# PSUM banks dealt in TensorE's order, ten groups in flight, and turns placed by given shares, in a graph network of four layers on one core

## The chip, the cores and the metric

The kernel runs on 1 core of one Trainium2 chip. The metric is the device time of one execution in microseconds; lower is better.

## The reference

The input is a table x of 100,000 nodes with 128 features (fp32), 25,000 edges (src, dst, sorted by dst), a feature row and a weight per edge. Four graph layers follow each other, each with a residual and a layer norm:

```
x = layernorm(x + L0(x))   # messages relu([x_src, x_dst, e] W1) W2, summed by dst; two-matrix update; its own layer norm
x = layernorm(x + L1(x))   # two SAGE convolutions: mean over a node's edges @ W_l + h @ W_r
x = layernorm(x + L2(x))   # two GCN layers with self loops
x = layernorm(x + L3(x))   # batch norm over all nodes, attention scores per edge, softmax by src, weighted sum
```

All products are fp32. At most 25,000 nodes are the end of an edge as dst and as many as src; for all others the layers are the same chain of small products without a sum over edges.

## The kernel before, in words

**Groups.** All work is cut into groups of 512 rows, held as a tile of 128 partitions x 512 fp32: 196 dense groups (all nodes, as if no edge ended there) and 49 groups of edges. A dense group is loaded as four 64 KB quarters in pieces of 128 bytes, transposed on VectorE (L1084), taken through 12 products of 128x512 on TensorE (L533: upd_h, xc, upd_o, var0, mix, var1, sage_h, sage_o, var2, gcn_h, gcn_o, var3), with ScalarE and VectorE steps between them, and stored. An edge group gathers the rows of its sources by four indirect DMAs on GpSimd (L505), transposes them on TensorE (L521), sums them by a scan on VectorE (L1426, L1222 in the message stage), and goes through one to three products and transposes.

**Streams and lanes.** A kind of group is a stream (`dense_stream` L978, `message_stream` L1127, `edge_stream` L1258, `rank_stream` L774, `hist_stream` L707, `src_found_stream` L674). A stream has slots; slot b works on groups b, b + slots, b + 2 slots and so on, with tiles of its own and a lane of semaphores. Before the change each slot of a stream with products also has one PSUM bank of its own (`banks[b]`), in which all its products land one after the other.

**Sweeps.** `sweep` (L596) runs some streams together; a block of small vector operations stands between two sweeps. They are:

| sweep | edge groups (slots) | dense groups (slots) | small stream (slots) |
|---|---|---|---|
| source, L1637 | 49 source groups (7) | none | slot_of, hist of the low digit (7 each) |
| message, L1642 | 49 (4) | 52 (4) | src_found (4) |
| edge 1, L1686 | 49 (3) | 68 (4) | rank (3), four `hot` steps |
| edge 2, L1711 | 49 (4) | 39 (3) | hist (4), two `count` steps |
| edge 3, L1716 | 49 (4) | 37 (3) | rank (4), two `hot` steps |
| edge 4, L1765 | 49 (7) | none | none; it also scatters to the output |
| attention, L1794 | 49 (7) | none | none |

The small streams sort the edges by src in two passes (hist counts digits, rank finds places and scatters records by four indirect DMAs, L510); src_found gathers one number per edge. Each has 49 groups.

**The order.** Each stream has a chain: its steps in order with an engine and a time each (L1114 for dense). `timetable` (L77) places a step of slot b at (times before it)/(whole chain) + b/slots, as a part of a round; `run_turns` (L96) writes every engine's instructions in the order of these places, round after round:

```python
                place = at / whole + b / s.slots
                if who == engine:
                    order.append((place % 1.0, int(place), n, b, m, s, step))
```

So the order is fixed when the program is built, each engine waits at its next turn whatever else is ready, and a slot's chain takes one round, in which every slot of every stream has one group. A stream with more rounds than the others goes on alone. The rounds in which all streams have a group stand in a loop; the first and the last ones are unrolled. SyncE issues all plain loads and stores in the same manner; a load waits until the slot's stores of the round before have landed.

Of the kernel before, what the change touches and what calls it, by code (L numbers as in the profile page):

```python
# [9 lines left out]

# [14 lines left out]
J = 4  # L25
GR = P * J
# [6 lines left out]
class Lane:  # L33


    KINDS = ("pe_done", "act_done", "dve_done", "pool_done", "loaded", "listed", "gathered", "scattered", "stored")

# [27 lines left out]
class Stream:  # L65
# [4 lines left out]
    def __init__(self, lanes, groups, chain, run, steps):  # L70
        self.slots, self.groups, self.chain, self.run, self.steps = len(lanes), groups, chain, run, steps

    def iters(self, b):
        return -(-(self.groups - b) // self.slots)


def timetable(engine, streams):  # L77
# [15 lines left out]
    return [(back, s, b, step) for _, back, _, b, _, s, step in order]  # L93


def run_turns(eng, engine, streams):  # L96
# [13 lines left out]
    if table and full > 2:  # L110
        with eng.Fori(1, full) as i:
            iteration(i)
    for i in range(max(1, full) if full > 2 else 1, whole + 1):
        iteration(i)
# [36 lines left out]
def build(nc, x, src, dst, edge_attr, edge_weight, w, out):  # L151
# [15 lines left out]
    with ctx:  # L167
# [36 lines left out]
        src_out_idx = dram("src_out_idx", [EP], I32)  # L204

        lanes = [Lane(sem, n, Lane.KINDS if n <= BANKS else Lane.INDEX_KINDS) for n in range(14)]
# [389 lines left out]
        def sweep(*streams):  # L596

            with nc.Block() as block:
# [379 lines left out]
        def dense_stream(part, lanes, banks, start, groups):  # L978

            slots = len(lanes)  # L980
            xr, xT, xc, hT, z, inv, rank_of = tiles(part, f"dense{start}_", slots, "xr", "xT", "xc", "hT", "z", "inv", "slot")
            rank_of = [t[:].bitcast(I32) for t in rank_of]
            PE = Steps(lanes, "pe_done", ["upd_h", "xc", "upd_o", "var0", "mix", "var1", "sage_h", "sage_o", "var2",
                                          "gcn_h", "gcn_o", "var3"])
            AC = Steps(lanes, "act_done", ["upd_h", "xc", "sq0", "inv0", "sq1", "inv1", "sage_h", "sq2", "inv2",
                                           "gcn_h", "sq3", "inv3", "inv34", "x3_squares"])
            DV = Steps(lanes, "dve_done", ["xT", "z0", "y0", "z1", "x1", "z2", "x2", "z3", "kept", "x4", "out", "x3"])
            LD = Steps(lanes, "loaded", [f"x{q}" for q in range(QUARTERS)] + ["slot"], 16)
            ST = Steps(lanes, "stored", [f"out{q}" for q in range(QUARTERS)], 16)
# [14 lines left out]
            def free(sp, k, b):  # L1004
                wait_alone(sp, *ST.all(k, b))
                wait_alone(sp, *DV.all(k, b))

            def sp_part(sp, step, k, b):
                row = row_of(k, b)
                if step == "load":  # L1010
                    if not is_first(k):
                        free(sp, k - 1, b)
                    for q in range(QUARTERS):
                        sp.dma_start(quarter(xr[b], q), dram_quarter(x, row, q)).then_inc(LD.sem[b], 16)
                    sp.dma_start(rank_of[b], slot_of[bass.ds(row, GR), :].rearrange("n a -> (n a)").partition_broadcast(P))\
                      .then_inc(LD.sem[b], 16)
                elif step == "out":
# [5 lines left out]
            def pe_part(pe, step, k, b):  # L1023
                bank = banks[b]
# [3 lines left out]
                elif step == "xc":  # L1028
                    pe.wait_ge(*AC.done("upd_h", k, b))
                    ins = features(bank, (centre, xT[b]))  # L1030
                elif step == "upd_o":
                    pe.wait_ge(*AC.done("xc", k, b))
# [16 lines left out]
                elif step == "gcn_o":  # L1049
                    pe.wait_ge(*AC.done("gcn_h", k, b))  # L1050
                    ins = features(bank, (W["gcn2"], hT[b]))
                ins.then_inc(PE.sem[b], 1)

            def act_part(act, step, k, b):
                bank = banks[b]
                if step == "xc":
# [24 lines left out]
            def dve_part(dve, step, k, b):  # L1081
# [6 lines left out]
                elif step in ("z0", "z1", "z2", "z3"):  # L1088
# [4 lines left out]
                    ins = nc.vector.scalar_tensor_tensor(out=z[b][:], in0=banks[b][:], scalar=centred_col[:, bias:bias + 1],  # L1093
# [12 lines left out]
                elif step == "x3":  # L1106
# [7 lines left out]
            chain = [("sp", "load", 3), ("dve", "xT", .9), ("pe", "upd_h", 1), ("act", "upd_h", .9),  # L1114
                     ("pe", "xc", 1), ("act", "xc", .9), ("pe", "upd_o", 1), ("dve", "z0", .9), ("act", "sq0", .9),
# [6 lines left out]
                     ("dve", "out", .9), ("sp", "out", 0), ("dve", "x3", .9), ("act", "x3_squares", 3)]  # L1122
            return Stream(lanes, groups, chain, {"sp": sp_part, "pe": pe_part, "act": act_part, "dve": dve_part, "free": free},
                          (PE, AC, DV, ST, LD))


        def message_stream(part, lanes, banks):  # L1127
# [50 lines left out]
            def pe_part(pe, step, k, b):  # L1178
                bank = banks[b]
# [3 lines left out]
                elif step == "eT":  # L1183
                    pe.wait_ge(*LD.all(k, b))
                    pe.wait_ge(*AC.done("tT", k, b))
# [18 lines left out]
            def act_part(act, step, k, b):  # L1204
# [10 lines left out]
                nc.scalar.activation(target[b][:], banks[b][:], func, **more).then_inc(AC.sem[b], 1)  # L1215

            def dve_part(dve, step, k, b):
# [6 lines left out]
                elif step == "z0":  # L1224
                    dve.wait_ge(*PE.done("upd_rows", k, b))
                    ins = nc.vector.tensor_tensor(z[b][:], banks[b][:], tr[b][:], ALU.add)
# [12 lines left out]
                elif step == "ln0_x":  # L1239
# [6 lines left out]
                     ("pe", "tT", .5), ("act", "tT", .7), ("pe", "eT", .5), ("act", "eT", .7), ("pe", "msg_h", 3),  # L1246
# [7 lines left out]
            return Stream(lanes, EG, chain, {"sp": sp_part, "pool": pool_part, "pe": pe_part, "act": act_part,  # L1254
                                             "dve": dve_part, "free": free}, (PE, AC, DV, PO, LD, IX, GA, ST))


        def edge_stream(part, lanes, banks, stage):  # L1258
# [88 lines left out]
            def pe_part(pe, step, k, b):  # L1347
                bank = banks[b]
# [33 lines left out]
            def act_part(act, step, k, b):  # L1382
                if step in ("tT", "h", "rows"):
                    act.wait_ge(*PE.done(step, k, b))
                    if step == "tT":
                        ins = nc.scalar.activation(tT[b][:], banks[b][:], ACT.Copy)
                    elif step == "h":
                        ins = nc.scalar.activation(yT[b][:], banks[b][:], ACT.Relu,
                                                   bias=colb["gcn_b1" if gcn else "sage_b1"][:])
                    else:  # L1390
                        ins = nc.scalar.activation(y[b][:], banks[b][:], ACT.Copy)
                elif step == "o":
                    act.wait_ge(*PE.done("o", k, b))
                    bias = 2 if gcn else 1
                    ins = nc.scalar.activation(sr[b][:], banks[b][:], ACT.Identity, bias=centred_col[:, bias:bias + 1])  # L1395
# [18 lines left out]
            def dve_part(dve, step, k, b):  # L1414
                if step == "weighted":
                    dve.wait_ge(*LD.all(k, b))
                    dve.wait_ge(*PE.done("sT", k, b))
                    ins = nc.vector.tensor_tensor(v[b][:], banks[b][:], weight[b][:], ALU.mult)
                elif step == "agg":
# [6 lines left out]
                    ins = nc.vector.tensor_tensor_scan(agg[b][:], mask[b][:], (v[b] if gcn else banks[b])[:],  # L1426
                                                       agg[b - 1][:, GR - 1:GR], ALU.mult, ALU.add)
                elif step == "self":
# [3 lines left out]
                    ins = nc.vector.tensor_tensor(v[b][:], banks[b][:], agg[b][:], ALU.add)  # L1432
# [9 lines left out]
                elif step == "z":  # L1442
                    dve.wait_ge(*PE.done("o_rows", k, b))
                    ins = nc.vector.tensor_tensor(z[b][:], banks[b][:], res[b][:], ALU.add)
# [10 lines left out]
                elif step == "sums":  # L1455
                    dve.wait_ge(*PE.done("sums", k, b))
                    ins = nc.vector.tensor_tensor(bn_part[b][:], bn_part[b][:], banks[b][:, 0:2], ALU.add)
# [3 lines left out]
            chain += [("dve", "weighted", .9)] if gcn else []  # L1461
            chain += [("dve", "agg", 1.5), ("pe", "tT", .5)]
            chain += [("dve", "self", .9), ("dve", "scaled", .8)] if gcn else [("act", "tT", .5), ("dve", "mean", .8)]
# [4 lines left out]
            else:  # L1468
# [6 lines left out]
            return Stream(lanes, EG, chain, {"sp": sp_part, "pool": pool_part, "pe": pe_part, "act": act_part,  # L1475
                                             "dve": dve_part, "free": free},
                          (PE, AC, DV, LD, IX, GA, ST) + ((SC,) if SC else ()))


# [159 lines left out]
        dense_shares = (52, 68, 39, DG - 159)  # L1639
        dense_from = [sum(dense_shares[:n]) for n in range(4)]  # L1640
        with ExitStack() as part:
            sweep(message_stream(part, lanes[0:4], bank[0:4]),  # L1642
                  dense_stream(part, lanes[4:8], bank[4:8], dense_from[0], dense_shares[0]),
                  src_found_stream(part, lanes[8:12]))
# [197 lines left out]
```

## Time and profile before

| | |
|---|---|
| median of 3 runs | 5966.52 us (5961.31 to 5968.87) |
| the profiled execution | 5975.87 us, of which 5973.9 us are the span of its instructions |
| busy over the span | PE 79%, DVE 68%, ACT 53%, POOL 49% |
| mean granted TensorE clock | 0.867 of full speed |
| DMA | 753.94 MB, 45.2% and 8.4% of the 16 engines' time on the two large queues |

Busy time of PE is the matmuls', whose ends are modelled: products that follow each other closely have rows that overlap. PEclk is the part of full speed that was granted, between 0.5 (1.2 GHz) and 1 (2.4 GHz). Names of tiles lack their numbers, so `edge_agg` is that of all four edge stages, which a stretch of time tells apart; the same holds for `dense__xT` and `rank_rec`.

### The profile page before, as it was taken

The numbers are of one execution on the slowest core, as the hardware profiler recorded it, in microseconds if no ns is written. First come the engines' busy times: TensorE is split into PE (matmuls) and PEld (weight loads), VectorE is DVE, ScalarE is ACT, GpSimd is POOL, SyncE is SP. The second block draws the span as 40 slices with busy tenths as digits, with TensorE's granted clock in tenths as the row PEclk, the third lists the DMA queues.
The fourth block names the chain that finished last, engine by engine and source line by source line (L and its number), as shares of the span: only waits on it lengthen the run. The fifth ranks groups of instructions, "written<-read, shape, count | busy, mean of one in ns | idle before, by whom it ended". The sixth has DMA issues, their size and how long they took to land. (4 is left out here: it accounts for less than half of the span.)

```text
span 5973.9 us, 72134 instructions
## 1 busy us (share of the span) xinstructions
PE 4743.9 (79%) x14238; PEld 2344.1 (39%) x14238; DVE 4047.7 (68%) x8591; ACT 3160.5 (53%) x6373; POOL 2907.1 (49%) x2807
## 2 busy tenths in 40 slices
PE   4999899999959999998677777677775776677675
PEld 1444344444423333433233333233332554444443
DVE  4888588888857777776455666688885444355554
ACT  2777566666636666666455666344443333344443
POOL 4666544444413333332222221455554777677776
PEclk9999899999979999999888999799998555666666
DMA  3878745555435555554656664566665666222221
GB/s 91 173 174 179 148 103 109 113 111 111 102 66 125 123 129 127 119 128 88 152 146 161 161 158 120 137 149 151 155 151 147 194 189 193 72 62 62 62 62 48
DMA packets 1634314, 753.94 MB, mean 126 GB/s; under 512 B 1365925, under 2 KB 1369014, under 8 KB 1633997
## 3 DMA queue, kind: packets, MB, share of 16 engines
q1 hardware_dynamic: 1546366, 625.86, 45.2%
q0 software_dynamic: 87808, 126.63, 8.4%
q14 instruction: 103, 0.84, 0.1%
q8 instruction: 37, 0.61, 0.0%
HBM read 520.15 MB, written 235.15 MB: 126 GB/s over the span
## 5 line engine op out<-in xcount | busy, mean ns | idle before, releaser
L505 POOL DMA_INDIRECT edge_sr<-table,edge_s_idx x784 | 809.5, 1032 | 1116.5 <-DMA edge_s_idx<-src_row 850.1
L533 PE MATMUL bank<-dense__hT,ones 128*128 128x512 f32 x1568 | 876.5, 651 | 116.9 <-ACT dense__hT L1065 114.1
L510 POOL DMA_INDIRECT record<-rank_rec,rank_rank x392 | 419.4, 1070 | 900.1 <-DVE rank_rank L820 794.8
L1065 ACT ACTIVATE dense__hT<-dense__z 128x512 f32<-128x512 f32 x784 | 491.5, 627 | 591.3 <-DVE dense__z L1093 587.6
L1068 ACT ACTIVATE dense__inv<-bank,eps 128x512 f32<-128x512 f32 x784 | 529.8, 680 | 280.0 <-PE bank L533 279.5
L1093 DVE SCALAR_TENSOR_TENSOR dense__z<-bank,centred_col,dense__xc 128x512 f32<-128x512 f32 x588 | 435.5, 741 | 194.8 <-PE bank L533 189.4
L533 PEld LDWEIGHTS bank<-dense__hT,ones 128*128 128x128 f32 x1568 | 289.7, 203 | 523.5 <-ACT dense__hT L1065 364.2
L533 PE MATMUL bank<-dense__xT,w_upd_x 128*128 128x512 f32 x392 | 231.7, 675 | 239.0 <-DVE dense__xT L1084 238.7
L1084 DVE STREAM_TRANSPOSE dense__xT<-dense__xr 128x512 f32<-128x512 f32 x196 | 138.7, 708 | 327.8 <-DMA dense__slot<-slot_of 327.3
L505 POOL DMA_INDIRECT msg_tr<-in_x_dram,msg_t_idx x196 | 189.7, 968 | 323.2 <-DMA msg_t_idx<-dst_gather_idx 272.5
L533 PE MATMUL bank<-dense__xc,w_gcn 128*128 128x512 f32 x392 | 226.5, 662 | 89.7 <-DVE dense__xc L1097 88.2
L811 DVE SCALAR_TENSOR_TENSOR rank_same<-rank_dig,rank_dig_col,earlier 128x512 bf16<-128x512 f32 x392 | 290.1, 740 | 0.9
L505 POOL DMA_INDIRECT own_end_val<-slot_of,own_end_idx x196 | 196.0, 1000 | 193.9 <-DMA own_end_idx<-src_pad 148.2
L505 POOL DMA_INDIRECT chain_xr<-in_x_dram,chain_idx x196 | 198.0, 1010 | 170.8 <-DMA chain_idx<-src_gather_idx 122.0
L1395 ACT ACTIVATE edge_sr<-bank,centred_col 128x512 f32<-128x512 f32 x98 | 67.2, 685 | 369.1 <-PE bank L533 369.1
L1062 ACT ACTIVATE dense__hT<-bank,c_upd_b 128x512 f32<-128x512 f32 x196 | 134.3, 685 | 238.6 <-PE bank L533 238.6
L521 PE MATMUL bank<-ident,edge_sr 128*128 128x128 f32 x784 | 144.4, 316 | 143.8 <-DMA edge_sr<-table,edge_s_idx 143.8
L510 POOL DMA_INDIRECT out_dram<-att_t,att_o_idx x196 | 215.0, 1097 | 74.7 <-issue 58.5
L505 POOL DMA_INDIRECT att_sr<-table,att_s_idx x196 | 215.0, 1097 | 74.1 <-issue 58.2
L533 PE MATMUL bank<-dense__xT,centre 128*128 128x512 f32 x392 | 217.6, 638 | 21.1 <-ACT dense__hT L1062 21.1
L533 PE MATMUL bank<-dense__z,mix 128*128 128x512 f32 x392 | 219.4, 643 | 15.1 <-DVE dense__z L1097 9.1
L510 POOL DMA_INDIRECT out_dram<-edge_sr,edge_o_idx x196 | 200.0, 1020 | 62.5 <-issue 56.0
(325 smaller groups left out, 11932.6 us busy)
## 6 DMA issues: line engine op xcount, KB each, us to landing
dense__xr<-in_x_dram SPq DMA_DIRECT2D x784, 64.0 KB
dense__slot<-slot_of SPq DMA_DIRECT2D x196, 256.0 KB
edge_tr<-table SPq DMA_DIRECT2D x196, 256.0 KB
edge_mask<-edge_rows SPq DMA_DIRECT2D x196, 256.0 KB
edge_scale<-edge_rows SPq DMA_DIRECT2D x196, 256.0 KB
out_dram<-dense__xr SPq DMA_DIRECT2D x780, 64.0 KB, 2.0
hist_dig<-digit SPq DMA_DIRECT2D x98, 256.0 KB, 3.7
table<-chain_h SPq DMA_DIRECT2D x98, 256.0 KB
```

What stands on the lines that cost most here:

```text
L505: pool.indirect_dma_start(out=rows_out, out_offset=None, in_=source, in_offset=bass.IndirectOffsetOnAxis(ap=idx[:, j:j + 1], axis=0)).then ...
L510: pool.indirect_dma_start(out=target, out_offset=bass.IndirectOffsetOnAxis(ap=idx[:, j:j + 1], axis=0), in_=rows_in, in_offset=None, **mor ...
L521: ins = nc.tensor.transpose(cols(target[:], j), rows(source, j), ident[:])
L533: ins = nc.tensor.matmul(target[:], weight[:], xT[:], start=(n == 0), stop=(n == len(terms) - 1))
L811: nc.vector.scalar_tensor_tensor(out=same[b][:], in0=dig[b][:], scalar=dig_col[b][:, j:j + 1], in1=earlier[:, j, :], op0=ALU.is_equal, op1 ...
L1062: ins = nc.scalar.activation(hT[b][:], bank[:], ACT.Relu, bias=bias[:])
L1065: ins = nc.scalar.activation(hT[b][:], z[b][:], ACT.Square)
L1068: ins = nc.scalar.activation(inv[b][:], bank[:], ACT.Abs_reciprocal_sqrt, bias=eps[:], scale=1.0 / D)
L1084: ins = nc.vector.transpose(xT[b][:], xr[b][:])
L1093: ins = nc.vector.scalar_tensor_tensor(out=z[b][:], in0=banks[b][:], scalar=centred_col[:, bias:bias + 1], in1=residual[b][:], op0=ALU.add ...
L1395: ins = nc.scalar.activation(sr[b][:], banks[b][:], ACT.Identity, bias=centred_col[:, bias:bias + 1])
```

## The change

**Banks.** A class `Ring` holds the banks (8; 7 in edge 1 and 3, where rank needs the last). `deal` takes every product of every slot as an arc of the round, from its TensorE step to the end of the step that reads it, and gives it a bank in which no other arc overlaps. Before a product, `take` makes TensorE wait for the reader of the arc before it in that bank, which can be another stream's. Products no longer wait for the product before in their own bank: dense xc comes straight after upd_h, message eT after tT, edge tT does not wait for the read of sT.

**Slots and groups.**

| sweep | edge slots | dense groups (slots) | small stream slots |
|---|---|---|---|
| message | 5 | 50 (5) | src_found 4 |
| edge 1 | 5 | 50 (5) | rank 3 |
| edge 2 | 6 | 36 (4) | hist 2 |
| edge 3 | 5 | 42 (5) | rank 3 |
| edge 4 | 6 | 18 (2) | none |

The 18 dense groups in edge 4 run while that stage scatters final rows of edges to the output. They therefore store by four indirect scatters on GpSimd each, which leave out the rows of nodes that are the end of an edge; their last transpose is a TensorE step, with a ScalarE copy. The list of their rows is made in the vector block before edge 4.

**Shares and phases.** `timed` gives each stream in these five sweeps a list of times for its chain, and a phase, by which all its places are moved in the round. The source and the attention sweep keep chain and banks. One more round is unrolled ahead of each loop. The core of the diff:

```diff
     def __init__(self, lanes, groups, chain, run, steps, ring=None, phase=0.0):
+class Ring:
+    def deal(self, streams):
+        arcs = []
...
+                for step, (engine, _, reader) in self.emptied[s].items():
+                    first = ends["pe", step][0] / whole + (b + s.phase) / s.slots
+                    last = ends[engine, reader][1] / whole + (b + s.phase) / s.slots
+                    arcs.append((first % 1.0, last - first, int(first), s, b, step))
+        arcs.sort(key=lambda arc: (arc[0], arc[4]))
...
+                fit = [n for n, row in enumerate(users)
+                       if all((at - a) % 1.0 >= other and (a - at) % 1.0 >= length for a, other, *_ in row)]
...
+    def take(self, pe, s, step, k, b):
+        row, place, back = self.turn[s, step, b]
+        i, at = k + back, place
+        while True:
+            at -= 1
+            if at < 0:
+                at, i = len(row) - 1, i - 1
...
+            _, _, back, other, c, product = row[at]
+            if not isinstance(i, int) or 0 <= i - back < other.iters(c):
+                _, counts, reader = self.emptied[other][product]
+                pe.wait_ge(*counts.done(reader, i - back, c))
+                return
...
-                place = at / whole + b / s.slots
+                place = at / whole + (b + s.phase) / s.slots
...
     iteration(0)
-    if table and full > 2:
-        with eng.Fori(1, full) as i:
+    iteration(1)
+    if table and full > 3:
+        with eng.Fori(2, full) as i:
...
             def pe_part(pe, step, k, b):
-                bank = banks[b]
+                ring.take(pe, me, step, k, b)
+                bank = ring.bank(me, step, b)
...
                 elif step == "xc":
-                    pe.wait_ge(*AC.done("upd_h", k, b))
+                    pe.wait_ge(*DV.done("xT", k, b))
...
                 elif step == "tT":
                     pe.wait_ge(*LD.all(k, b))
-                    pe.wait_ge(*DV.done("weighted" if gcn else "agg", k, b))
...
+            def pool_part(pool, step, k, b):
+                wait_alone(pool, *IX.all(k, b))
+                wait_alone(pool, *AC.done("out", k, b))
+                for j in range(J):
+                    scatter(pool, out, o_idx[b], rows(xr[b], j), j, SC.sem[b], limit=N - 1)
...
-        dense_shares = (52, 68, 39, DG - 159)
+        dense_shares = (50, 50, 36, 18, DG - 154)
...
-            sweep(edge_stream(part, lanes[0:4], bank[0:4], 2),
-                  dense_stream(part, lanes[4:7], bank[4:7], dense_from[2], dense_shares[2]),
-                  hist_stream(part, lanes[7:11], 1, HI_CHUNKS))
+            ring = Ring(bank)
+            sweep(timed(edge_stream(part, lanes[0:6], ring, 2), 0,
+                                 (3, 8, 0.45, 0.57, 0.47, 1.83, 1.3, 0.94, 0.96, 0.6, 1, 1.18, 0.71, 0.8, 1, 2.42)),
+                  timed(dense_stream(part, lanes[6:10], ring, dense_from[2], dense_shares[2]), 0.674,
+                                 (5.3, 0.91, 1, 0.3, 0.65, 0.39, 0.89, 0.47, 1.45, 1, 0.92, 1.33, 1.4, 0.87, 0.83, 1, 1.95, 0.9,
+                                  0.97, 0.9, 1, 0.57, 1.78, 2.63, 0.9, 1.14, 1, 1.49, 1, 0.9, 1.15, 1.29, 0.71, 0.9, 0, 1.35,
+                                  1.16, 0.06, 1.37, 3)),
+                  timed(hist_stream(part, lanes[11:13], 1, HI_CHUNKS), 0.003,
+                                 (3.35, 2.13, 3.12)))
...
-            sweep(edge_stream(part, lanes[many], bank[many], 4))
+            ring = Ring(bank)
+            sweep(timed(edge_stream(part, lanes[0:6], ring, 4), 0,
...
+                  timed(dense_stream(part, lanes[6:8], ring, dense_from[3], dense_shares[3], listed_rows=True), 0.25,
...
+            @block.gpsimd
+            def _(pool):
+                pool.iota(place[:], pattern=[[1, GR]], base=late_row, channel_multiplier=GR).then_inc(counted, 1)
...
+                dve.wait_ge(counted, 1)
+                nc.vector.tensor_copy(place_f[:], place[:])
+                dve.wait_ge(slots_in, 16)
+                link(dve, nc.vector.tensor_scalar(taken_f[:], taken[:], 0.0, float(OOB), ALU.is_ge, ALU.mult))
+                link(dve, nc.vector.tensor_tensor(place_f[:], place_f[:], taken_f[:], ALU.add))
+                nc.vector.tensor_copy(place[:], place_f[:]).then_inc(places_ready, 1)
```

## Rows read from the trace of the kernel before

**Rows 1.** Windows view, one stretch per stage; header names the columns.
```profile
core 0: us, PE busy (x) PEld busy (x) DVE busy (x) ACT busy (x) POOL busy (x), PEclk, DMA share, GB/s
73.00:694.00 621.00, 591.15 (x1764) 286.52 (x1764) 485.51 (x931) 432.45 (x736) 395.58 (x392) 1.00 0.78 167
694.00:1706.00 1012.00, 934.34 (x2522) 420.65 (x2522) 827.58 (x2049) 643.03 (x1172) 448.42 (x441) 0.98 0.50 104
1729.00:2835.00 1106.00, 989.84 (x3200) 426.88 (x3200) 832.87 (x1671) 662.24 (x1167) 404.27 (x392) 0.96 0.55 119
2845.00:3743.00 898.00, 681.03 (x1720) 295.04 (x1720) 526.05 (x900) 517.46 (x1320) 194.58 (x196) 0.89 0.60 149
3750.00:4580.00 830.00, 604.70 (x1966) 283.77 (x1966) 652.67 (x1318) 373.55 (x653) 418.32 (x392) 0.90 0.62 146
4590.00:5130.00 540.00, 368.69 (x1470) 273.70 (x1470) 239.99 (x490) 182.70 (x735) 411.71 (x392) 0.54 0.64 188
```

**Rows 2.** Timeline of PE in the third edge stage: start, length.
```profile
3243.18 1.02 PE L533 MATMUL bank<-edge_v,w_sage_l 128*128 128x512 f32 x2
3244.04 1.02 PE L533 MATMUL bank<-edge_tT,w_sage_r 128*128 128x512 f32 x2
...
3253.68 0.60 PE L521 MATMUL bank<-ident,edge_tr 128*128 128x128 f32 x4
3254.11 1.02 PE L533 MATMUL bank<-dense__hT,w_gcn 128*128 128x512 f32 x2
```

**Rows 3.** Instructions on the aggregate tiles, one stage each: first and last start.
```profile
L1222 DVE TENSOR_TENSOR_SCAN msg_agg<-msg_mask,msg_agg,msg_eT x49: 1240/1253/1283, 730.0 to 1644.3; 128x512 f32<-128x512 f32 x49
...
L1426 DVE TENSOR_TENSOR_SCAN edge_agg<-edge_mask,edge_agg,bank x49: 1261/1271/1280, 1768.9 to 2779.8; 128x512 f32<-128x512 f32 x49
...
L1426 DVE TENSOR_TENSOR_SCAN edge_agg<-edge_mask,edge_agg,bank x49: 1236/1272/1280, 2878.5 to 3689.6; 128x512 f32<-128x512 f32 x49
...
L1426 DVE TENSOR_TENSOR_SCAN edge_agg<-edge_mask,edge_agg,edge_v x49: 1271/1277/1300, 3788.7 to 4551.6; 128x512 f32<-128x512 f32 x49
...
L1426 DVE TENSOR_TENSOR_SCAN edge_agg<-edge_mask,edge_agg,edge_v x49: 1270/1277/1306, 4603.9 to 5104.0; 128x512 f32<-128x512 f32 x49
```

**Rows 4.** Waits view, stretches 2845:3743 and then 3750:4580.
```profile
DVE dense__xT L1084 <- DMA dense__slot<-slot_of: 121.1, 24, 11.3
...
PE bank L533 <- DVE dense__xT L1084: 82.3, 24, 27.1
...
PE bank L533 <- DVE dense__xT L1084: 74.2, 27, 15.9
```

**Rows 5.** Groups by line, DVE, stretch 1729:2835: count, busy us, mean ns.
```profile
L811 DVE SCALAR_TENSOR_TENSOR rank_same<-rank_dig,rank_dig_col,earlier 128x512 bf16<-128x512 f32 x196 | 144.7, 738 | 0.0
L804 DVE TENSOR_SCALAR rank_hot<-rank_dig,iota_bin 128x512 bf16<-128x512 f32 x196 | 95.3, 494 | 1.6 <-DMA rank_rec<-record 1.6
...
L1084 DVE STREAM_TRANSPOSE dense__xT<-dense__xr 128x512 f32<-128x512 f32 x68 | 48.1, 707 | 96.7 <-DMA dense__slot<-slot_of 96.3
```

**Rows 6.** Windows view, steady stretches of message and second edge stages.
```profile
800.00:1600.00 800.00, 761.38 (x2100) 348.33 (x2100) 691.92 (x1723) 529.18 (x967) 383.88 (x378) 1.00 0.53 111
2900.00:3700.00 800.00, 620.19 (x1602) 273.81 (x1600) 486.35 (x836) 477.75 (x1238) 179.09 (x180) 0.91 0.63 155
```

**Rows 7.** Tile views of rank_rec, then hist_dig: landing times, one DVE count.
```profile
DMA to landing us min/median/max: 3.9/4.5/6.0
...
L728 DVE TENSOR_SCALAR_CACHE_REDUCE hist_hot<-hist_dig,iota_bin x294: 703/739/745, 79.8 to 3706.2; 128x512 f32<-128x512 f32 x147
...
DMA to landing us min/median/max: 3.3/3.7/6.6
```

**Rows 8.** Groups by line, POOL, stretch 4590:5130.
```profile
L505 POOL DMA_INDIRECT edge_sr<-table,edge_s_idx x196 | 211.7, 1080 | 101.1 <-issue 54.8 <-DMA edge_o_idx<-dst_out_idx 42.6 <-ACT edge_sr L575 3.7
L510 POOL DMA_INDIRECT out_dram<-edge_sr,edge_o_idx x196 | 200.0, 1020 | 62.5 <-issue 56.0 <-ACT edge_sr L575 6.5
```

**Rows 9.** Timeline of DVE between two sweeps.
```profile
1713.49 0.68 DVE L1676 TENSOR_TENSOR pick<-pick,has 49x512 f32<-49x512 f32 x1
```

More of the change, by code:

```diff
@@ L77, in timetable, with timed @@
+def timed(s, phase, times):
+    assert len(times) == len(s.chain)
+    s.phase, s.chain = phase, [(who, step, time) for (who, step, _), time in zip(s.chain, times)]
+    return s
 def timetable(engine, streams):
@@ L596, in sweep @@
         def sweep(*streams):
+            for ring in {s.ring: None for s in streams if s.ring}:
+                ring.deal(streams)
             with nc.Block() as block:
@@ L975, in source_stream, with dense_stream @@
                                              "dve": dve_part, "free": free}, (PE, AC, DV, IX, GA, ST))
-        def dense_stream(part, lanes, banks, start, groups):
+        def dense_stream(part, lanes, ring, start, groups, listed_rows=False):
             slots = len(lanes)
+            o_idx = tiles(part, f"dense{start}_", slots, "o_idx", shape=(J,), dt=I32)[0] if listed_rows else None
             xr, xT, xc, hT, z, inv, rank_of = tiles(part, f"dense{start}_", slots, "xr", "xT", "xc", "hT", "z", "inv", "slot")
@@ L1092, in dve_part @@
                     dve.wait_ge(*PE.done(made, k, b))
-                    ins = nc.vector.scalar_tensor_tensor(out=z[b][:], in0=banks[b][:], scalar=centred_col[:, bias:bias + 1],
+                    if step == "z0":
+                        dve.wait_ge(*AC.done("xc", k, b))
+                    ins = nc.vector.scalar_tensor_tensor(out=z[b][:], in0=ring.bank(me, made, b)[:], scalar=centred_col[:, bias:bias + 1],
                                                          in1=residual[b][:], op0=ALU.add, op1=ALU.add)
@@ L1178, in pe_part @@
             def pe_part(pe, step, k, b):
-                bank = banks[b]
+                ring.take(pe, me, step, k, b)
+                bank = ring.bank(me, step, b)
                 if step == "tT":
@@ L1214, in act_part @@
                 more = {} if bias is None else {"bias": bias}
-                nc.scalar.activation(target[b][:], banks[b][:], func, **more).then_inc(AC.sem[b], 1)
+                nc.scalar.activation(target[b][:], ring.bank(me, step, b)[:], func, **more).then_inc(AC.sem[b], 1)
             def dve_part(dve, step, k, b):
@@ L1347, in pe_part @@
             def pe_part(pe, step, k, b):
-                bank = banks[b]
+                ring.take(pe, me, step, k, b)
+                bank = ring.bank(me, step, b)
                 if step == "sT":
@@ L1417, in dve_part @@
                     dve.wait_ge(*PE.done("sT", k, b))
-                    ins = nc.vector.tensor_tensor(v[b][:], banks[b][:], weight[b][:], ALU.mult)
+                    ins = nc.vector.tensor_tensor(v[b][:], ring.bank(me, "sT", b)[:], weight[b][:], ALU.mult)
                 elif step == "agg":
@@ L1431, in dve_part @@
                     dve.wait_ge(*PE.done("tT", k, b))
-                    ins = nc.vector.tensor_tensor(v[b][:], banks[b][:], agg[b][:], ALU.add)
+                    ins = nc.vector.tensor_tensor(v[b][:], ring.bank(me, "tT", b)[:], agg[b][:], ALU.add)
                 elif step == "scaled":
```

203 lines of the change are left out of this document (156 added, 47 removed).

## The prediction

> **What bounds the kernel now.** I first read the windows view with one stretch per stage [rows 1]. The six sweeps are the source stage (to 694), the message stage, edge stages 1 to 4 and the attention. TensorE is busy 92% of the message stage, 89% of edge 1, 76% of edge 2, 73% of edge 3 and 68% of edge 4. Those shares flatter it: back to back, a 128x512 product starts 0.86 us after the one before it (3243.18, 3244.04), though its row reads 1.02, and four 128x128 transposes take 0.43 (3253.68 to 3254.11) [rows 2]. By these prices a dense group is 12 products = 10.3 us, a message group 7 products and 3 transposed tiles = 7.3, an edge group 3.0 in stages 1 and 2 and 2.2 in stage 3, a rank group about 1 (my estimate for its small matmuls).
>
> Next the round. The scan runs once per edge group, and (last start - first start)/48 from [rows 3] is the time per group: 19.0, 21.1, 16.9, 15.9 and 10.4 us. Times the slots of that stream this is a round of 76.2, 63.2, 67.6, 63.6 and 72.9 us. TensorE's need per round is 4 x 10.3 + 4 x 7.3 = 70.4 (92% of the round), 4 x 10.3 + 3 x 3.0 + 3 = 53.2 (84%), 3 x 10.3 + 4 x 3.0 = 42.9 (63%) and 30.9 + 8.8 + 4 = 43.7 (69%). So the message stage has little to give; edge 2 and 3 have 20 us per round that no engine needs. The waits view says where it goes there: TensorE stood 82.3 and 74.2 us for the dense xT, and VectorE 121.1 us for the load behind it [rows 4]. The turn of the load is laid out as 3 parts of some 40; it comes later, and every later turn on an in-order engine moves with it. Edge 4 is GpSimd's: 392 indirect DMAs cost (211.7 + 200.0 + 54.8 + 56.0)/392 = 1.33 us each with their issue gaps, 522 of 540 us [rows 8].
>
> **The change, part by part.**
>
> *Waits and instructions.* Each product gains a wait for the last reader of its bank. The edge product at 3243.18 already has two waits before it and starts 0.86 us after its forerunner, as one with a single wait does [rows 2]: a met wait costs nothing. An unmet one is at most the reader's 0.7 us. Ten groups on 7 or 8 banks keep each bank about a third full, so I take 0. Products xc, eT and tT no longer wait for ScalarE or VectorE; that shortens a chain that is shorter than its round: 0. Peeling one more round out of each loop, source and attention too: 0. The vector block before edge 4 gains four operations like the 0.68 us one [rows 9] and small DMAs beside a larger load: 1 us, between 0 and 5.
>
> *Rounds with all streams.* New needs per round are:
> - message, 5 dense + 5 message: TensorE 88.
> - edge 1, 5 + 5 + 3 rank: 51.5 + 15 + 3 = 69.5.
> - edge 2, 4 dense + 6 edge + 2 hist: TensorE 59.2. DMA comes near: from [rows 6] 0.53 x 76.2 = 40.4 engine-us for 4 dense and 4 message groups (1.25 MB each), and 0.63 x 67.6 = 42.6 for 3 dense and 8 MB of the rest give 6.5 per dense group and 2.9 per MB, so 26 + 11 x 2.9 = 58. The source stage runs at a share of 0.78 [rows 1].
> - edge 3, 5 + 5 + 3: TensorE 51.5 + 11 + 3 = 65.5. VectorE: a dense group is 12 operations like L1084 [rows 5], 8.5 us, 7.3 with overlap (my estimate); 652.7 - 37 x 7.3 leaves 7.8 per edge and rank pair, half each, so 36.5 + 19.5 + 11.7 = 68.
> - edge 4, 6 edge + 2 dense: GpSimd 56 indirect DMAs x 1.33 = 75.
>
> The new shares give the load 5.3 to 6 parts and put every turn by a share of its own, so I expect a fill of 95% in the first two (message has 92% now), less where two resources are level: rounds of 93, 73.5, 69, 72.5 and 80 us. Ends: the bare need (no stall) and the old fill. Time from first to last scan is 48 x round/slots: 893, 706, 552, 696, 640. Outside it, a ramp and a drain of 98, 95, 87, 67 and 40 us (stretch of [rows 1] less scans of [rows 3]) stay.
>
> *Streams left alone.* The small streams keep few slots, and this speaks against the change. Hist has 2 (25 rounds beside 9), rank 3 (17 beside 10), src_found 4 (13 beside 10). After the large streams' drain there remain 15 rounds of hist, about 5.5 of rank twice, 5 groups of src_found. A hist round is landing 3.7 + 2 x (0.74 + 0.08): 5.7 us, in all 85 [rows 7]. A rank slot's circle is 3 issues 1.4, landing 4.5, hot 1.9, inner 3.3, rank 0.5, four scatters 5.3, landing 2.5 = 19.4 us [rows 5, 7, 8]: 107 us in edge 1, 101 in edge 3 (two hot fewer). Src_found: 4 groups x 5 + 13 = 33. In all 326 us, between 230 (loads overlap the drain) and 430 (each rank turn waits for the one before).
>
> **The sum.** Message 893 + 98 + 33 = 1024 (+12). Edge 1 706 + 95 + 107 = 908 (-198). Edge 2 552 + 87 + 85 = 724 (-174). Edge 3 696 + 67 + 101 = 864 (+34). Edge 4 680 (+140). Block +1. Total -185 on 5975.9 (the span 5973.9 and 2 around it) = 5791. The median of the three runs is 9 us lower, so 5782; I say 5780. Of the saving in edge 1 and the loss in edge 4, 18 dense groups are the reason: 18 x 10.3 = 185 us of TensorE moved from where it is short to where GpSimd is.
>
> **TensorE's clock.** Steady, edge 2 has a granted clock of 0.91, the message stage 1.00 [rows 6]; edge 4 has 0.54 at a need of some 3.9 us in 10.4 (0.86 + 3 x 0.43 and, my estimate, 1.7 for its sums) [rows 1]. With the dense groups its need is about 46 of 80 us, 58%, near edge 2's 63%, so I take 0.9 there. If it stayed at 1.2 GHz, the need would be 90 us a round, and the stage 80 us longer. The Trainium skill, "TensorE: Matmul & The Clock Gate", section "A second HAM failure mode: psum-queue depth-cycling", speaks against the change: a kernel that cycled through banks idled between groups so often that the clock went back and forth. The message stage has eight banks in turn too, at 1.00, so this trace does not bear it out; rival 4 prices it.
>
> **Rivals.**
> 1. *Near the bare need* (17%). Rounds 91, 71.5, 64.5, 69, 77; leftovers 270. For: an order fitted per stage. Against: DMA at 0.9 in edge 2. That is another -185 to -200: 5590.
> 2. *Leftovers cost more* (15%). Rank rounds of 26 us, hist of 8, as streams with few slots step in lockstep; edge 2 held at the source stage's DMA share, 58/0.78 = 74 us. +72 + 34 + 40: 5925.
> 3. *The fill stays* (10%), slower. Place: rounds of edge 2 and 3. The load's lateness was only a symptom, and bank waits tie the streams to each other. At the old fills (edge 1 84%, 83 us; edge 2 63%, 93 us; edge 3 VectorE 80%, 84 us) edge 1 gives -107, edge 2 +18, edge 3 +144; with message +12 and edge 4 +140 that is +207: 6175. It decides from rounds of about 78 us in all three edge stages.
> 4. *The clock goes back and forth* (6%). At 0.91 in message, edge 1 and edge 3 the needs grow by a tenth on TensorE: +86, +70 and +40: 5975. This is also what the rule of the Trainium skill would bring here.
> The forecast itself has 52%, 5680 to 5880.
>
> **How the numbers follow.** A measurement tells 0.2% (12 us) from no change. Faster: forecast 52, rival 1 17, rival 2 13 of 15, half of rival 4: 85%. Same: 3%. Slower: rival 3 and the rest, 12%. The range 5580 to 5950 leaves out rival 3, half of rival 4 and the better tail of rival 1.
>
> **What would show it.** Right: scans 18.6, 14.7, 11.5, 14.5 and 13.3 us apart per group; TensorE waiting little for xT in edge 2; after edge 2's last dense group some 85 us with only hist on VectorE, after edge 1's and 3's some 100 us of rank; edge 4 near 680 us with its clock near 0.9. Wrong: edge 2 rounds over 80 us, leftovers that vanish into the drain, or waits of TensorE on readers in other streams.

## The result and the profile after

The changed kernel takes 5541.99 us (median of 4 runs, 5533.39 to 5551.74) against 5967.69 for the kernel before: 0.928 of it, 95% interval 0.926 to 0.931. 5780 was forecast, with 5950 to 5580 as its range, so the result lies 38 us below the range; the gain is more than twice the one forecast. The profiled span is 5533.2 us (before 5973.9).

The windows view of the five changed stages, message to edge 4, answers to [rows 1] (columns as there):

```profile
694.00:1657.00 963.00, 885.94 (x2478) 420.37 (x2478) 756.72 (x2054) 599.13 (x1142) 480.98 (x441) 0.96 0.47 109
1661.00:2510.00 849.00, 707.53 (x2768) 351.63 (x2768) 700.11 (x1435) 499.87 (x897) 406.48 (x392) 0.91 0.64 139
2514.00:3215.00 701.00, 558.60 (x1652) 264.28 (x1652) 501.66 (x875) 478.31 (x1275) 197.70 (x196) 0.91 0.75 187
3218.00:4020.00 802.00, 599.94 (x2086) 287.68 (x2086) 687.40 (x1394) 406.66 (x728) 418.46 (x393) 0.87 0.70 156
4023.00:4700.00 677.00, 475.95 (x1974) 280.40 (x1974) 371.62 (x725) 338.96 (x1025) 490.48 (x464) 0.86 0.61 170
```

The counts differ a little from those before, since the dense groups are dealt out anew over the stages. Message, edge 2 and edge 3 take less time for nearly as much or more of that work, and the DMA share of edge 2 went from 0.60 to 0.75. The granted clock of the whole stage fell in edge 1 (0.96 to 0.91) and edge 3 (0.90 to 0.87); the stretches from the middle of the stages, below, show that this is not the full rounds'. The instructions on the aggregate tiles, one row for each stage, answer to [rows 3]:

```profile
L1345 DVE TENSOR_TENSOR_SCAN msg_agg<-msg_mask,msg_agg,msg_eT x49: 1283/1284/1285, 716.8 to 1560.9; 128x512 f32<-128x512 f32 x49
...
L1552 DVE TENSOR_TENSOR_SCAN edge_agg<-edge_mask,edge_agg,bank x49: 1264/1271/1276, 1689.9 to 2352.2; 128x512 f32<-128x512 f32 x49
...
L1552 DVE TENSOR_TENSOR_SCAN edge_agg<-edge_mask,edge_agg,bank x49: 1274/1276/1278, 2536.3 to 3068.5; 128x512 f32<-128x512 f32 x49
...
L1552 DVE TENSOR_TENSOR_SCAN edge_agg<-edge_mask,edge_agg,edge_v x49: 1268/1274/1285, 3245.2 to 3859.2; 128x512 f32<-128x512 f32 x49
...
L1552 DVE TENSOR_TENSOR_SCAN edge_agg<-edge_mask,edge_agg,edge_v x49: 1271/1279/1326, 4040.1 to 4626.1; 128x512 f32<-128x512 f32 x49
```

(Last start - first start)/48 is now 17.6, 13.8, 11.1, 12.8 and 12.2 us per edge group, which makes rounds of 88.0, 69.0, 66.5, 64.0 and 73.2 us. The prediction's bare needs were 88, 69.5, 59.2, 68 and 75.

The next view shows how little is left in these rounds: stretches from the middle of each stage.

```profile
760.00:1560.00 800.00, 799.97 (x2266) 382.70 (x2266) 682.09 (x1863) 543.93 (x1042) 404.16 (x368) 1.00 0.50 116
1700.00:2340.00 640.00, 640.00 (x2305) 316.49 (x2304) 561.88 (x1082) 463.81 (x835) 305.68 (x295) 1.00 0.74 161
2560.00:3060.00 500.00, 467.83 (x1435) 226.89 (x1434) 386.75 (x628) 408.75 (x1120) 175.22 (x172) 0.99 0.86 215
3280.00:3760.00 480.00, 463.30 (x1498) 216.48 (x1497) 465.12 (x882) 329.86 (x595) 237.96 (x225) 0.99 0.85 185
4080.00:4600.00 520.00, 378.72 (x1617) 228.72 (x1616) 299.48 (x578) 270.02 (x836) 403.68 (x382) 0.89 0.66 183
```

In the message stage PE is busy 799.97 of 800 us, in edge 1 640.00 of 640; in edge 3 PE has 463 and DVE 465 of 480; in edge 2 PE has 468 of 500 at a DMA share of 0.86. Edge 2 keeps the largest gap: its round of 66.5 us is 7 us above TensorE's 59.2 and 8 above the 58 forecast for DMA, and no run here shows what sets it. A busy share of 100% still holds overlapping rows, so the starts have to be looked at too. PE's timeline in the message stage:

```profile
1202.40 1.02 PE L615 MATMUL bank<-dense__xT,w_upd_x 128*128 128x512 f32 x2
1203.26 1.02 PE L615 MATMUL bank<-dense__z,mix 128*128 128x512 f32 x2
1204.11 0.63 PE L609 MATMUL bank<-ident,msg_eT 128*128 128x128 f32 x4
1204.58 1.02 PE L615 MATMUL bank<-msg_sT,w_msg_out 128*128 128x512 f32 x2
1205.44 1.02 PE L615 MATMUL bank<-dense__xT,centre 128*128 128x512 f32 x2
```

The products start 0.86 and 0.85 us apart, and the four transposes take 0.47: the prices of [rows 2], with no gap. What TensorE waited for before, the dense xT in edge 2 (82.3 us, and 121.1 us of VectorE for the load, [rows 4]), is smaller:

```profile
PE bank L615 <- DVE dense__xT L1193: 69.6, 19, 42.7
DVE dense__xT L1193 <- DMA dense__slot<-slot_of: 57.5, 28, 15.2
```

The longest of these TensorE waits, 42.7 us, is the first one, at the start of the stage. The other 18 make 26.9 us; before, the 23 behind the first (27.1 us) made 55.2. The load is still late 57.5 us in all.

From the first gather of a stage to the first of the next, the stages took 1036, 1115, 905, 839 and 551 us, and now take 967, 853, 705, 805 and 680: -69, -262, -200, -34 and +129, together -436 of the -441 between the two spans.

### The profile page after: what moved, and what is told of

It is laid out like the page before. It is cut to its first block and busy times, and to the rows that moved or that the text cites. A ratio compares the mean times of both kernels' runs of the same rounds, so it can differ in the third digit from the quotient of the medians.

```text
span 5533.2 us, 70737 instructions
## 1 busy us (share of the span) xinstructions
PE 4381.1 (79%) x14310; PEld 2245.7 (41%) x14310; DVE 3967.2 (72%) x8577; ACT 3102.3 (56%) x6391; POOL 3022.5 (55%) x2880
## 5 line engine op out<-in xcount | busy, mean ns | idle before, releaser
L615 PE MATMUL bank<-dense__hT,ones 128*128 128x512 f32 x1568 | 819.4, 610 | 43.7 <-ACT dense__hT L1174 42.8
L587 POOL DMA_INDIRECT msg_tr<-in_x_dram,msg_t_idx x196 | 227.3, 1160 | 394.1 <-DMA msg_t_idx<-dst_gather_idx 347.5
L615 PEld LDWEIGHTS bank<-dense__hT,ones 128*128 128x128 f32 x1568 | 273.5, 194 | 295.0 <-issue 229.1
L615 PE MATMUL bank<-dense__xT,w_upd_x 128*128 128x512 f32 x392 | 218.2, 640 | 209.8 <-DVE dense__xT L1193 208.1
L592 POOL DMA_INDIRECT out_dram<-att_t,att_o_idx x196 | 213.6, 1090 | 75.7 <-issue 58.2
L812 DVE TENSOR_SCALAR_CACHE_REDUCE hist_hot<-hist_dig,iota_bin 128x512 f32<-128x512 f32 x294 | 212.1, 736 | 45.1 <-DMA hist_dig<-digit 43.9
L592 POOL DMA_INDIRECT out_dram<-edge_sr,edge_o_idx x196 | 206.3, 1053 | 59.7 <-issue 58.2
L592 POOL DMA_INDIRECT slot_of<-ends_val,ends_idx x196 | 199.3, 1017 | 59.7 <-issue 59.4
L587 POOL DMA_INDIRECT att_dr<-table,att_d_idx x196 | 197.5, 1008 | 59.7 <-issue 59.4
L603 PE MATMUL bank<-ident,edge_sr 128*128 128x128 f32 x784 | 129.8, 292 | 120.2 <-DMA edge_sr<-table,edge_s_idx 119.8
L615 PE MATMUL bank<-dense__hT,w_sage_r 128*128 128x512 f32 x392 | 208.5, 614 | 16.1 <-ACT dense__hT L1171 15.9
```

The costliest lines, as they stand in the source:

```text
L587: pool.indirect_dma_start(out=rows_out, out_offset=None, in_=source, in_offset=bass.IndirectOffsetOnAxis(ap=idx[:, j:j + 1], axis=0)).then ...
L592: pool.indirect_dma_start(out=target, out_offset=bass.IndirectOffsetOnAxis(ap=idx[:, j:j + 1], axis=0), in_=rows_in, in_offset=None, **mor ...
L603: ins = nc.tensor.transpose(cols(target[:], j), rows(source, j), ident[:])
L615: ins = nc.tensor.matmul(target[:], weight[:], xT[:], start=(n == 0), stop=(n == len(terms) - 1))
L812: nc.vector.tensor_scalar(hot[b][:], dig[b][:], iota_bin[:, c:c + 1], None, ALU.is_equal, ALU.add, accum_out=hist[:, c, bass.ds(k * slots ...
```

## The experiments

Each is an edit of the changed kernel (experiment 6: of the kernel before), timed against the kernel before on the same chip. The kernel before took 5952.48 to 5967.69 us in these sessions, so a difference in microseconds between two sessions can be off by some 15 us, and the ratios are the surer measure: experiment 1's 172 us are 3.1% of the kernel before, which is 187. "Per group" is always (last - first)/48 of the scans.

**1. The fitted step times.**

```diff
-    s.phase, s.chain = phase, [(who, step, time) for (who, step, _), time in zip(s.chain, times)]
+    s.phase = phase
```

> The changed kernel with the fitted step times left out (each stream keeps the round numbers of its own chain; phases, slots, groups and dealt banks stay). Three theories. Shares: the full rounds come from the fitted places of the turns; then the time per edge group goes back towards the old fills, message 17.6 to about 18.5 us, edge 1 13.8 to 15.5, edge 2 11.1 to 13, edge 3 12.8 to 14.5, and the kernel takes 5800 or more. Flight (ten groups in flight give slack enough for any order) and banks (products of a group no longer tied to one bank): it stays within 60 us of 5542.

5713.66 us, ratio 0.960 (0.958 to 0.961): 172 us slower than the change. The message stage is untouched (17.6 per group), edge 1 takes 14.2, edge 3 13.4, and edge 2 most of the loss:

```profile
L1552 DVE TENSOR_TENSOR_SCAN edge_agg<-edge_mask,edge_agg,bank x49: 1270/1274/1277, 2547.4 to 3172.2; 128x512 f32<-128x512 f32 x49
```

13.0 per group instead of 11.1. The forecasts of both sides are missed (5800 or more; within 60 us of 5542), and both have a part: the fit is worth 172 us, but the message stage needs none of it.

**2. No phases either.** `s.phase = 0.0` in place of the line above.

> The changed kernel without fitted step times (as in the run before) and without phases too: ten groups in flight and dealt banks alone. Flight: within 60 us of the run without step times (5714), message at its need of 17.6 us per group again. If the phases did the work there, message goes over 19 us per group and the kernel over 5850.

5877.76 us, ratio 0.989 (0.987 to 0.991), so the phases are worth another 164 us, and the flight theory's number was missed. Of the other side's two signs the kernel's time came (over 5850), the message stage's 19 us per group did not. Edge 1 goes to 16.4 per group, message to 18.5:

```profile
L1345 DVE TENSOR_TENSOR_SCAN msg_agg<-msg_mask,msg_agg,msg_eT x49: 1270/1278/1285, 718.5 to 1605.2; 128x512 f32<-128x512 f32 x49
```

By stage, counted as above from first gather to first gather, leaving out the phases costs 46 us in message, 108 in edge 1 and 39 in edge 3, but edge 2 gets 27 us shorter and edge 4 7. With the chains' own step times, edge 2's phases (0.674 for its dense groups) did harm.

**3. Slots and groups of before, banks dealt, neither fit nor phases.** Slots 4 + 4, 3 + 4, 4 + 3, 4 + 3; dense groups 52, 68, 39, 37; edge 4 alone with 7.

```diff
-    s.phase, s.chain = phase, [(who, step, time) for (who, step, _), time in zip(s.chain, times)]
+    s.phase = 0.0
...
-            sweep(timed(message_stream(part, lanes[0:5], ring), 0,
+            sweep(timed(message_stream(part, lanes[0:4], ring), 0,
...
-        dense_shares = (50, 50, 36, 18, DG - 154)
+        dense_shares = (52, 68, 39, 0, DG - 159)
```

> Slots and dense groups of before, banks dealt, no fitted step times and no phases. Against the kernel before it has the dealt banks and the products that no longer wait for each other (and the dense load at 6 parts), nothing else. Flight: seven or eight groups in flight leave a round of 60 to 76 us little slack, whatever the banks are, so it stays within 100 us of 5960, the sweeps moving both ways as with the load alone. Banks: 5700 or less.

6088.38 us, ratio 1.023 (1.021 to 1.025), 2.3% slower than before and a little outside the 100 us. Edge 1 has 24.9 per group (21.1 before), edge 2 15.2 (16.9), and the message stage, here with the same chain, phase and banks as in experiment 2 but eight groups in flight for ten:

```profile
L1345 DVE TENSOR_TENSOR_SCAN msg_agg<-msg_mask,msg_agg,msg_eT x49: 1273/1275/2468, 717.8 to 1733.2; 128x512 f32<-128x512 f32 x49
```

21.2 per group against 18.5. That pair is the cleanest measure of the flight: 129 us of scans in one stage, for nearly the same work. Edge 1's numbers cannot be compared so: with 68 dense groups its need is 53.2/3 = 17.7 us per edge group, with 50 it is 69.5/5 = 13.9. In edge 3 the time per edge group is about the same, 14.3 here and 14.2 at ten in flight, but there with one dense group for each, here with three for four.

Dealt banks, with the new order of the chains and the load's 6 parts, gain nothing at the old slots. Against experiment 6, which has the load's 6 parts and nothing else of the change, they cost 3.2 points (1.023 against 0.991). The chains differ as well (xc right behind upd_h, edge tT ahead of the scan), and no run here has the dealt banks without that order.

**4. Slots and groups of before, with banks, fit and phases of the change.**

> The changed kernel with slots and dense groups of before (4+4, 3+4, 4+3, 4+3, edge 4 alone with 7), banks dealt and fitted step times kept. Shares and banks: the rounds are full with eight in flight too, per edge group 17.6 us in message, 17.7 in edge 1, 11 in edge 2 and 13 in edge 3; no stream is left alone, so the sum is 5350 or less, faster than the change itself. Flight: the old rounds of 21.1, 16.9 and 15.9 us per group come back in edge 1 to 3 and the kernel takes about 5950.

6122.08 us, ratio 1.027 (1.026 to 1.029). The shares theory in its strong form falls, and so does the number of the flight theory. The rows of message and edge 1:

```profile
L1345 DVE TENSOR_TENSOR_SCAN msg_agg<-msg_mask,msg_agg,msg_eT x49: 1269/1273/1856, 714.8 to 1854.7; 128x512 f32<-128x512 f32 x49
...
L1552 DVE TENSOR_TENSOR_SCAN edge_agg<-edge_mask,edge_agg,bank x49: 1269/1274/1279, 1986.2 to 3025.3; 128x512 f32<-128x512 f32 x49
```

23.8 per group in the message stage, worse than any other order of it, and 21.6 in edge 1; edge 2 and 3 have 15.3 and 15.5. Step times and phases fitted to ten groups are no good for eight: against experiment 3, without them, the kernel is 34 us slower.

**5. The same with a bank for each slot.** `deal` puts all arcs of a slot into one bank; `take` is unchanged.

```diff
-        for start, pick in itertools.product(range(len(arcs)), (max, min)):
+        slots = [(s, b) for s in streams if s.ring is self for b in range(s.slots)]
...
+        users = [[arc for arc in arcs if (arc[3], arc[4]) == slot] for slot in slots]
```

> The same as the run with slots and groups of before, but every slot has one bank of its own again, and each product waits for the reader of the product before it in that slot. Banks: it loses what the run with dealt banks had gained, 100 us or more. Shares: it stays within 40 us of that run (TensorE waits about 1 us more for xc in each of 196 dense groups, partly hidden). Flight: both are near 5950.

6683.59 us, ratio 1.123 (1.118 to 1.129): 561 us more than experiment 4 in the same order of turns. Edge 1's row, and what TensorE waited for there:

```profile
L1551 DVE TENSOR_TENSOR_SCAN edge_agg<-edge_mask,edge_agg,bank x49: 1271/1274/1278, 1999.6 to 3253.7; 128x512 f32<-128x512 f32 x49
...
PE bank L602 <- DVE edge_agg L1551: 161.1, 49, 4.3
```

26.1 per group, and 161 us in which TensorE stood before the transposes of tT for the scan that reads sT, in 49 of 49 groups; in experiment 4 that row does not exist. Edge 2 has such a wait too, 133.1 us in 49 groups. By stage the own banks cost 9 us in message, 229 in edge 1, 210 in edge 2, 109 in edge 3 and 8 in edge 4. The order of the change sets tT's turn ahead of the scan, and only dealt banks let it. In the kernel before tT stands behind the scan in the chain, and TensorE's waits in edge 1 have no row for the scan, so this is a price of own banks with this order, not with any. In the message stage own banks cost next to nothing.

**6. The kernel before, dense load at 6 parts of its chain for 3.**

```diff
-            chain = [("sp", "load", 3), ("dve", "xT", .9), ("pe", "upd_h", 1), ("act", "upd_h", .9),
+            chain = [("sp", "load", 6), ("dve", "xT", .9), ("pe", "upd_h", 1), ("act", "upd_h", .9),
```

> The kernel before with one number changed: the dense load has 6 parts of the chain, not 3. If the late load sets the rounds of edge 2 and 3, VectorE's wait for the load (121 and 71 us) goes, and these stages get about 60 us shorter each, edge 1 about 50: 5800. If the load's lateness was a symptom, it stays within 20 us of 5967.

5899.6 us, ratio 0.991 (0.989 to 0.993): 60 us of gain, about a third of the way to the first number (167 us) and three times the second's 20. Edge 1, then edge 2:

```profile
L1426 DVE TENSOR_TENSOR_SCAN edge_agg<-edge_mask,edge_agg,bank x49: 1230/1279/1281, 1785.5 to 2893.9; 128x512 f32<-128x512 f32 x49
...
L1426 DVE TENSOR_TENSOR_SCAN edge_agg<-edge_mask,edge_agg,bank x49: 1269/1273/1281, 2993.7 to 3666.7; 128x512 f32<-128x512 f32 x49
```

Edge 2 went from 16.9 to 14.0 per group and edge 3 from 15.9 to 14.9, as the lateness theory has it, but edge 1 from 21.1 to 23.1, and message from 19.0 to 19.6. VectorE still waited 80.7 us for the load in edge 2 (121.1 before). One number of one chain moves single stages by up to 143 us, in both directions, because it moves every later turn.

**7. The 18 dense groups back in edge 1.** `dense_shares = (50, 68, 36, 0, DG - 154)`, edge 4 alone with 7 slots.

> The changed kernel with the 18 dense groups of edge 4 back in edge 1 (68 in 5 slots, 14 rounds), edge 4 alone with 7 slots. Edge 1 gets 18 x 10.3 = 185 us of TensorE longer, less some 60 us because rank's 17 rounds then stand beside 14 rounds; edge 4 goes from 680 to 550 us. Sum 5535 to 5560: the move gains nothing by itself. If edge 1 cannot take rank's leftovers beside the dense rounds, 5610.

5538.65 us, ratio 0.930 (0.929 to 0.932), the change's own 0.928: moving the groups is worth nothing that could be told apart. Edge 1 is 1008 us for 853, edge 4 543 for 680, so these two together are some 19 us longer; edge 3, which the edit leaves alone, came out 16 us shorter (789 for 805), and no run shows why. Edge 1's scans, and then a window after the last of them:

```profile
L1552 DVE TENSOR_TENSOR_SCAN edge_agg<-edge_mask,edge_agg,bank x49: 1260/1270/1275, 1690.5 to 2353.6; 128x512 f32<-128x512 f32 x49
...
2380.00:2530.00 150.00, 134.20 (x404) 56.28 (x403) 125.45 (x260) 102.92 (x181) 31.31 (x30) 1.00 0.41 78
```

The full rounds are the same, and in the leftovers PE is busy 134 of 150 us on five dense slots and rank.

**8. Four slots for the small streams.** `lanes[11:15]` for rank in edge 1 and 3 and for hist in edge 2.

> The changed kernel with four slots for rank (edge 1, 3) and hist (edge 2), so 13 rounds of the small streams beside 10 and 9. Leftovers as a loss: outside the scans edge 1, 2 and 3 go from 190, 172 and 191 us to about 130, 115 and 130, the rounds get 1 to 4 us longer; 5420. Rival: VectorE and the turns in the full rounds lose as much as the ends win, 5520 to 5560.

5408.94 us, ratio 0.909 (0.907 to 0.910): faster than both kernels. The scans of edge 1, 2 and 3:

```profile
L1552 DVE TENSOR_TENSOR_SCAN edge_agg<-edge_mask,edge_agg,bank x49: 1260/1270/1274, 1686.4 to 2355.1; 128x512 f32<-128x512 f32 x49
...
L1552 DVE TENSOR_TENSOR_SCAN edge_agg<-edge_mask,edge_agg,bank x49: 1270/1274/1278, 2475.6 to 3039.3; 128x512 f32<-128x512 f32 x49
...
L1552 DVE TENSOR_TENSOR_SCAN edge_agg<-edge_mask,edge_agg,edge_v x49: 1264/1270/1285, 3161.4 to 3790.6; 128x512 f32<-128x512 f32 x49
```

The full rounds got longer by 7, 32 and 15 us in sum (669, 564 and 629 for 662, 532 and 614), as they take more of the small work; outside them 124, 118 and 130 us remain of 190, 172 and 191.

**9. The wait of xc for ScalarE put back.**

```diff
                 elif step == "xc":
-                    pe.wait_ge(*DV.done("xT", k, b))
+                    pe.wait_ge(*AC.done("upd_h", k, b))
```

> The changed kernel with one wait put back: the dense product xc, which now comes right behind upd_h in TensorE's order, waits again for ScalarE's read of upd_h (about 0.2 us to the end of the product, 0.7 for the read). If TensorE's turns are what the full rounds consist of, each of the 178 dense groups beside full rounds costs about 1 us: 5542 + 180 = 5720. If ten groups in flight give slack that takes it up, it stays within 30 us of 5542.

5581.41 us, ratio 0.938 (0.936 to 0.940): 39 us more in microseconds, 57 by the ratios, not 180 and not within 30. I had taken it that xc stands right behind upd_h everywhere. PE's timeline above shows otherwise: in the message stage mix, a transposed tile and msg_out lie between 1202.40 and 1205.44. Only in edge 2 is upd_h the forerunner (36 groups). TensorE now waits there, and also in edge 3, where mix lies between the two (the rows of edge 2, then edge 3):

```profile
L615 PE MATMUL bank<-dense__xT,centre 128*128 128x512 f32 x72 | 41.3, 656 | 32.8 <-ACT dense__hT L1171 32.8
...
L615 PE MATMUL bank<-dense__xT,centre 128*128 128x512 f32 x84 | 47.6, 649 | 42.0 <-ACT dense__hT L1171 42.0
```

32.8 and 42.0 us are 0.9 and 1.0 us per group, as priced, in 78 of the 178 groups. In message and edge 1 it waits 0.8 us in each stage, where more than one other product's time lies between. From the start of upd_h to that of xc it is now 3.06 us in edge 3 and 1.97 in edge 2 (medians), so ScalarE's read of upd_h ends later in edge 3, and the forerunner alone does not tell the price. Of the 75 us of waits, 15.5 us show in edge 2's length and 26.5 in edge 3's; the other stages changed by under 3.

## Why the prediction was wrong

**The step that failed is the fill of the full rounds.** That is the part of a round that its busiest resource is at work. I took fills of 95, 95, 86, 94 and 94% of the needs. Four of the five stages reached the bare need or went under it. In time between first and last scan:

| | forecast | measured |
|---|---|---|
| message | 893 | 844 |
| edge 1 | 706 | 662 |
| edge 2 | 552 | 532 |
| edge 3 | 696 | 614 |
| edge 4 | 640 | 586 |

That is 249 us, and the median missed the forecast by 238. In edge 3 part of it is the need itself: I had VectorE at 68 us a round by a halved remainder and a factor for overlap; the round is 64.0 with VectorE busy 97%, so its work is 62 us and the price was 10% too high. In edge 4 the 56 indirect DMAs of a round fit into 73.2 us where 75 were priced:

```profile
L587 POOL DMA_INDIRECT edge_sr<-table,edge_s_idx x196 | 210.6, 1074 | 92.1 <-issue 57.3 <-DMA edge_o_idx<-dst_out_idx 34.5 <-ACT dense__xr L1164 0.3
L592 POOL DMA_INDIRECT out_dram<-edge_sr,edge_o_idx x196 | 206.3, 1053 | 59.7 <-issue 58.2 <-ACT dense__xr L1164 1.2 <-DMA edge_o_idx<-dst_out_idx 0.3
L592 POOL DMA_INDIRECT out_dram<-dense__xr,dense__o_idx x72 | 73.6, 1022 | 46.6 <-ACT dense__hT L1186 21.6 <-issue 21.0 <-ACT dense__xr L1164 3.7
```

(210.6 + 206.3 + 73.6 and issue gaps of 57.3 + 58.2 + 21.0)/464 is 1.35 us each, close to the forecast's 1.33. Steadily 12.2 x 6 / 56 is 1.31: they go one behind the other, and the stage is GpSimd's.

**Why the fill came to 100%** is settled in its parts, not in one cause. From the kernel before, dealt banks with the new chain order and load share cost 2.3% at eight in flight (experiment 3). Ten in flight bring 3.4 points (2 against 3; that step has the moved groups and the fewer slots of the small streams in it too), the phases 2.9 (1 against 2), the fitted step times 3.1 (the change against 1). The fit does not carry over to the old slots (4), and this order needs dealt banks in the edge stages (5). The change was one thing whose parts do not add up alone; I had priced banks at 0, gave the order a few per cent of fill, and did not see that two more groups in flight and the phase are worth as much. Why a phase is worth 164 us stays open: it moves turns of one stream against the other, and no run here separates which of them. Nor does one separate the dealt banks from the new chain order.

**The leftovers were right in sum, in part by luck.** Outside the scans the stages now take 122, 190, 172, 191 and 94 us (121, 104, 94, 76 and 51 before): 323 us more, 326 forecast. Term by term: edge 1 86 for 107, edge 2 78 for 85, edge 3 115 for 101, src_found 1 for 33 (it hides in the drain) and edge 4 43 for 0, since the dense groups ramp up and drain there too (without them, in experiment 7, edge 4 has 50 us outside the scans for 94). So 57 us that were not forecast, in edge 3 and 4, made up for 60 too many elsewhere. That streams left alone run on after the large ones was as told: rank's turns at the end of edge 1, on VectorE,

```profile
2406.53 0.16 DVE L904 TENSOR_TENSOR rank_rank<-bank,rank_above 128x4 int32<-128x4 f32 x1
...
2412.76 0.16 DVE L904 TENSOR_TENSOR rank_rank<-bank,rank_above 128x4 int32<-128x4 f32 x1
...
2419.03 0.16 DVE L904 TENSOR_TENSOR rank_rank<-bank,rank_above 128x4 int32<-128x4 f32 x1
...
2425.52 0.16 DVE L904 TENSOR_TENSOR rank_rank<-bank,rank_above 128x4 int32<-128x4 f32 x1
```

come 6.2, 6.3 and 6.5 us apart, and a slot's circle of 19.4 us over three slots is 6.5. Experiment 8 takes it out in part and wins 133 us. TensorE has little to do there, and its granted clock is low, here in edge 1's leftovers:

```profile
2353.00:2510.00 157.00, 28.24 (x343) 17.45 (x341) 107.58 (x294) 14.19 (x26) 82.94 (x80) 0.57 0.20 45
```

This is where the clock of the whole stage falls from 0.96 to 0.91.

**The rivals.** Rival 1, near the bare need, comes nearest. Its rounds were 91, 71.5, 64.5, 69 and 77: four were undercut, edge 2's was not reached (66.5), and its leftovers of 270 us were not either (323), so at 5590 it was still 48 us too slow. Rival 3, old fills that stay, is near experiments 3 and 4, at the old slots; in the changed kernel rounds of 69, 66.5 and 64 us are far below its 78. Rival 4, the clock: the middle of message and edge 1 has a granted clock of 1.00 and edge 2 and 3 0.99, up from 0.91 in edge 2 [rows 6]. So cycling through dealt banks did not lower it here. The Trainium skill, "TensorE: Matmul & The Clock Gate", section "A second HAM failure mode: psum-queue depth-cycling", tells of a kernel in which it did; this trace does not bear that out for this one. Edge 4's 0.89 was forecast as 0.9. The DMA share of the source stage, 0.78, is no ceiling (rival 2): edge 2 runs at 0.86, with 58 us per round forecast and 0.86 x 66.5 = 57 measured.

**The move of 18 groups** was told as 185 us of TensorE out of edge 1 against 140 more in edge 4. Experiment 7 has it as 155 against 137, and a total within the noise.

## What to carry to other kernels

Where every engine's order is fixed when the program is built, first compute the bare need per round of each engine: a stage whose round is 20 us above every need is waiting on its order, and here most of that could be had (edge 2 ends 7 us above its need, edge 3 2 us above VectorE's 62). Try more groups in flight as well as a better order: here neither was enough alone, and with more groups than accumulators the accumulators must be shared. Fit order, phases and slots together, since a fit to other slots can be worse than none; and count what each stream does after the longest one has ended. After an edit of the order, look at every stage: one number moved stages both ways.

## What was not expected

- The same order of turns with a bank for each slot for dealt banks costs 561 us (experiment 5 against 4), only 9 of them in the message stage, while dealt banks with the new chain order at the old slots gain nothing (experiment 3). The worth of a resource depends on the order it permits.
- Eight groups in flight in the message stage gave 19.0, 19.6, 21.2 and 23.8 us per group under four orders, for a need of 17.6 or less; ten gave 18.5, 17.6 and 17.6 under three.
- A DMA share of 0.86 over 500 us in edge 2 left TensorE busy 94% of the time.
